# Graph attention in two layers on eight cores: the projection stage re-ordered, first exponents inside it, masks by a copy of their own, turned rows copied by ScalarE

## The diff under test

- The rows are loaded in five parts, not four. A pair's `project_v` follows its `project_y` at once, and not one pair later; the rows of pair p+2 are turned after it. VectorE does 7 small steps of statistics in each pair, not 8, at other places. The three late weights are scaled in pairs 5 to 7 (scales in pair 4), not 6 to 8.
- The exponents of chunks 0 and 1 (11 ScalarE instructions) are made in pairs 9 to 12, from score columns of the first 12 tiles that are ready after pair 7; the score row of strip 0 is spread through a free part of a PSUM bank in pair 8. `bound(0)` runs in pair 11, `bound(1)` after the last pair.
- The mask's adjacency is loaded straight into `mask1` by two more DMAs of GpSimd's queue, after chunk 10's load (416 columns of 26 tiles, cast to bf16). VectorE turns it into mask values in place, 2 tiles at a time, in 13 steps in strips 3 to 8.
- The 26 copies of turned rows go from VectorE to ScalarE.
- The scaled `v` tiles are made in chunks 0, 2, 3, 4 and not 0, 1, 2, 3.

```diff
-    X_PARTS = [(0, 4), (4, 10), (10, 16), (16, 26)]
+    X_PARTS = [(0, 4), (4, 10), (10, 16), (16, 22), (22, 26)]
-        LATE_HIGH = (6, 7, 8)
-        V_AT = {0: range(0, 8), 1: range(8, 14), 2: range(14, 20), 3: range(20, 26)}
+        LATE_HIGH = (5, 6, 7)
+        V_AT = {0: range(0, 8), 2: range(8, 14), 3: range(14, 20), 4: range(20, 26)}
+        SOON = CHUNKS[1][1] + 1
+        SOON_COLS = 8
+        EXP_AT = {9: (0, 0, 3), 10: (0, 3, 6), 11: (1, 6, 9), 12: (1, 9, 11)}
+        MASK_AT = {k: n for n, k in enumerate([k for k in range(3 * CPS, NK) if k % CPS < 2][:T // 2])}
...
     # GpSimd
-                    if k - AR < OWN_CHUNKS:
-                        pool.wait_ge(mask1_ok, k - AR + 1)
...
             for k in range(AR, NK):
                 load_adj(k)
+                if k == 2 * CPS:
+                    for n in range(UT):
+                        w = min(SW, OWN - n * SW)
+                        pool.dma_start(mask1[:, :, n * SW:n * SW + w], strips[n, :, :, 0:w]).then_inc(mask1_loaded, 16)
...
     # ScalarE, the pairs
             for p in range(PAIRS):
                 y_high(p)
-                if p + 2 < PAIRS:
+                if p == SOON_COLS:
+                    nc.scalar.activation(slb[:, 0:SW]..., y_banks(p)[:, :, D + 6:D + 6 + P], ACT.Copy).then_inc(slb0_ok, 1)
+                if p == 1:
+                    turned_high(2)
+                v_keep(p)
+                if 1 <= p < PAIRS - 2:
                     turned_high(p + 2)
-                if p >= 1:
-                    v_keep(p - 1)
                 if p in LATE_HIGH:
                     weight_high(EARLY + LATE_HIGH.index(p))
+                if p in EXP_AT:
+                    if p == min(EXP_AT):
+                        act.wait_ge(w_split, len(GROUPS))
+                        act.wait_ge(bcol_ok, 1)
+                        act.wait_ge(slb0_ok, 1)
+                    expo(*EXP_AT[p])
...
     # ScalarE, the chunks
+            columns()
             for k in range(NK + 4):
...
-                if k < NK:
+                if 2 <= k < NK:
                     expo(k)
...
+                if k % CPS == 2 and s >= 1:
+                    for i in tiles:
+                        turn_copy(i - UT)
...
     # VectorE, the pairs
-            rows_next = itertools.chain(x_stats(2), x_stats(3))
-            for _ in range(2):
-                next(rows_next)
+            rows_next = itertools.chain(x_stats(2), x_stats(3), x_stats(4))
             for p in range(PAIRS):
-                for _ in range(4):
-                    next(rows_next, None)
-                y_low(p)
-                if p + 2 < PAIRS:
-                    turned_low(p + 2)
-                for _ in range(4):
-                    next(rows_next, None)
                 if 1 <= p < 1 + len(LATE_HIGH):
                     vec.wait_ge(late_w_loaded, 16)
                     biggest_weight(EARLY + p - 1)
-                if p == LATE_HIGH[0] - 2:
+                if p == LATE_HIGH[0] - 1:
                     weight_scales(EARLY, len(GROUPS))
+                if p == SOON_COLS - 1:
+                    columns_soon(0, SOON)
+                for _ in range(2):
+                    next(rows_next, None)
+                y_low(p)
+                for _ in range(2):
+                    next(rows_next, None)
+                if p == 1:
+                    turned_low(2)
+                if 1 <= p < PAIRS - 2:
+                    turned_low(p + 2)
+                for _ in range(3):
+                    next(rows_next, None)
+                if p == SOON_COLS:
+                    v.tensor_scalar(bcol[:, 0:SOON], smt[:, 0:SOON, 4], -0.99, LN_K, ALU.mult, ALU.add).then_inc(bcol_ok, 1)
...
+                if p == PAIRS - 2:
+                    bound(0, None)
+            columns_soon(SOON, T)
...
+            bound(1, None)
...
     # VectorE, the chunks
-                if k < OWN_CHUNKS:
-                    w = min(SW, OWN - s * SW)
-                    v.tensor_scalar(mask1[:, a:z, s * SW:s * SW + w], a_ring[:, k % AR, 0:z - a, 0:w], MASKED, -MASKED, ALU.mult, ALU.add).then_inc(mask1_ok, 1)
...
-                if k % CPS == 2 and s >= 1:
-                    for i in tiles:
-                        turn_copy(i - UT)
+                if k in MASK_AT:
+                    if k == min(MASK_AT):
+                        vec.wait_ge(mask1_loaded, 16 * UT)
+                    m = mask1[:, 2 * MASK_AT[k]:2 * MASK_AT[k] + 2, :]
+                    v.tensor_scalar(m, m, MASKED, -MASKED, ALU.mult, ALU.add).then_inc(mask1_ok, 1)
...
     # TensorE, the pairs
                 project_y(p)
-                if p + 2 < PAIRS:
+                if p == 1:
+                    turn_pair(2)
+                project_v(p)
+                if 1 <= p < PAIRS - 2:
                     turn_pair(p + 2)
-                if p >= 1:
-                    project_v(p - 1)
-                if p == LATE_HIGH[0] - 3:
+                if p == LATE_HIGH[0] - 2:
                     pe.wait_ge(v_raw, p)
                     biggest_weights(acc[4], EARLY, len(GROUPS), amax_mm)
-            project_v(PAIRS - 1)
```

More of the change, by code:

```diff
@@ L188, in build @@
         nmx_ok, gbk_ok, cols_ok, ycols_ok, bcol_ok = sem("nmx_ok"), sem("gbk_ok"), sem("cols_ok"), sem("ycols_ok"), sem("bcol_ok")
-        sl_mm, slb_ok = sem("sl_mm"), sem("slb_ok")
+        sl_mm, slb_ok, slb0_ok, amax_read = sem("sl_mm"), sem("slb_ok"), sem("slb0_ok"), sem("amax_read")
         g_mm, g_hi, g_lo, nd_ok = sem("g_mm"), sem("g_hi"), sem("g_lo"), sem("nd_ok")
@@ L198, in build @@
         q_mm, q_hi, q_lo = sem("q_mm"), sem("q_hi"), sem("q_lo")
-        mask1_ok, rows_loaded, rows_ones = (sem(n) for n in ("mask1_ok", "rows_loaded", "rows_ones"))
+        mask1_ok, mask1_loaded, rows_loaded, rows_ones = (sem(n) for n in ("mask1_ok", "mask1_loaded", "rows_loaded", "rows_ones"))
         sc_mm, mx_ok = sem("sc_mm"), sem("mx_ok")
@@ L257, in build, with group_tiles @@
         V_UNDER_X = [min(T, under(WR * W_BYTES + r * X_BYTES, X_BYTES)) for r in range(XR)]
-        S_GROUPS = -(-T // 4)
+        S_GROUPS = -(-(T - UT) // 4)
+        SOON = CHUNKS[1][1] + 1
+        SOON_COLS = 8
+        EXP_AT = {9: (0, 0, 3), 10: (0, 3, 6), 11: (1, 6, 9), 12: (1, 9, 11)}
+        assert SOON <= 2 * SOON_COLS - 2 and EXP_AT[12][2] == CHUNKS[1][1]
+        def group_tiles(g):
+            return range(UT + 4 * g, min(T, UT + 4 * g + 4))
+        MASK_AT = {k: n for n, k in enumerate([k for k in range(3 * CPS, NK) if k % CPS < 2][:T // 2])}
         FIRST_OUT = {CPS * (s + 1) + 3: s for s in range(NS - 1)}
         SECOND_OUT = {CPS * (s + 1) + 4: s for s in range(NS - 1)}
-        OWN_CHUNKS = -(-OWN // SW) * CPS
+        MASKS = len(MASK_AT)
         Q_CHUNK = 4 * CPS + 4
@@ L368, in less_biggest @@
                 nc.gpsimd.tensor_tensor(sc[h][:, a:z], sc[h][:, a:z], off[h].unsqueeze(1).broadcast_to([P, z - a, WIDTH[h]]), ALU.add).then_inc(odd_sub_ok, 1)
-            pool.wait_ge(mask1_ok, OWN_CHUNKS)
+            pool.wait_ge(mask1_ok, MASKS)
             for n, (h, a, z) in enumerate(SCORES):
@@ L423, in turned_high, with spread, expo, turn_copy @@
                 nc.scalar.activation(ht[:, 0:KC, 2 * p * P:2 * (p + 1) * P], tr[p % 2][:, :].rearrange("p (k i) -> p k i", k=KC), ACT.Relu).then_inc(xt_hi, 1)
+            def spread(g):
+                act.wait_ge(sl_mm, g + 1)
+                a, w = group_tiles(g)[0] * P, len(group_tiles(g)) * P
+                nc.scalar.activation(slb[:, a:a + w], tr[g % 2][:, 0:w], ACT.Copy).then_inc(slb_ok, 1)
+            def expo(k, j0=None, j1=None):
+                s, a, z = chunk(k)
+                if k >= WR:
+                    act.wait_ge(part_lo, k - WR + 1)
+                elif V_UNDER_W[k]:
+                    act.wait_ge(v_lo, V_UNDER_W[k])
+                for j in range(a if j0 is None else j0, z if j1 is None else j1):
+                    nc.scalar.activation(w_ring[:, k % WR, j - a, :], slb[:, s * SW:(s + 1) * SW], ACT.Exp,
+                                         bias=bcol[:, j:j + 1], scale=-0.99).then_inc(exp_ok, 1)
+            def turn_copy(n):
+                act.wait_ge(turn_mm, n + 1)
+                nc.scalar.activation(ht[:, :, n * P:(n + 1) * P], tr16[n % 2][:, 0:4 * P].rearrange("p (q i) -> p q i", q=2 * KC),
+                                     ACT.Copy).then_inc(turn_out, 1)
             weight_high(G_GC)
@@ L431, in _ @@
                 y_high(p)
-                if p + 2 < PAIRS:
+                if p == SOON_COLS:
+                    nc.scalar.activation(slb[:, 0:SW].rearrange("p (u i) -> p u i", u=UT), y_banks(p)[:, :, D + 6:D + 6 + P],
+                                         ACT.Copy).then_inc(slb0_ok, 1)
+                if p == 1:
+                    turned_high(2)
+                v_keep(p)
+                if 1 <= p < PAIRS - 2:
                     turned_high(p + 2)
-                if p >= 1:
-                    v_keep(p - 1)
                 if p in LATE_HIGH:
```

(105 more changed lines are left out.)

## What the kernel has to compute

```python
def L0(x, adj, W_sa, a_sa, W_gcnb, b_gcnb, Wa, ba, Wb, bb):      # adj_a = adj_b = adj
    s = adj @ x
    attn_a = sigmoid(concat([s, x], 1) @ Wa.T + ba)
    attn_b = sigmoid(concat([s, x], 1) @ Wb.T + bb)
    h = x @ W_sa
    scores = (h @ a_sa[0, :256])[:, None] + (h @ a_sa[0, 256:])[None, :]
    e = where(adj != 0, exp(-leaky_relu(scores, 0.01)), 0.0)
    x_a = (e / (sum(e, axis=1) + 1e-5)) @ h
    x_b = adj @ (x @ W_gcnb) + b_gcnb
    return sigmoid(attn_a * x_a + attn_b * x_b)

def L1(x, adj, weight, bias, node_w, edge_w):
    node_att = softmax(x @ node_w, axis=0)
    h = x @ edge_w
    edge_att = softmax(where(adj > 0, h @ h.T, -9e15), axis=1)
    return adj * (node_att * edge_att) @ (x @ weight) + bias

# x (3327, 256), adj (3327, 3327), float32
h = maximum(layernorm(x), 0);  x = x + L0(h, adj, ...)
h = maximum(layernorm(x), 0);  x = x + L1(h, adj, ...)
```

## Baseline

| what | value |
|---|---|
| time, median of 3 (lowest, highest) | 486.0 us (485.52, 504.23) |
| profiled execution: its time / span of its slowest core | 485.51 us / 483.7 us |
| TensorE matmuls busy | 442.4 us, 91% |
| VectorE busy | 421.5 us, 87% |
| ScalarE busy | 346.2 us, 72% |
| GpSimd busy | 80.8 us, 17% |
| GpSimd's DMA queue (adjacency, software_dynamic) | 22.16 MB, 32.0% of 16 engines |
| granted TensorE clock, mean of the profiled core | 0.972 |
| TensorE from 130 to 400 us | busy throughout |

### One profiled run, no edit

The page is one execution under the profiler, slowest core; times in us unless marked ns, Lnnn a source line. Parts: engine busy times, 40 slices in busy tenths (PEclk is TensorE's granted clock), DMA queues, the critical chain, the costliest instruction groups (busy, mean ns, idle before and its releaser), DMA issues.

```text
span 483.7 us, 10464 instructions; the slowest of 8 cores (481.2 to 483.7 us)
## 1 busy us (share of the span) xinstructions
PE 442.4 (91%) x4059; PEld 383.0 (79%) x4059; DVE 421.5 (87%) x954; ACT 346.2 (72%) x674; POOL 80.8 (17%) x118
## 2 busy tenths in 40 slices
PE   8785999757899999999999999999999999983887
PEld 8664888646688888888888888888888888883665
DVE  1986255999899999999999999999999986889884
ACT  1232467999599888889898988898989833546580
POOL 1153210010112201001101010110101001448200
PEclk9978899989899999999999999999999999998899
DMA  7839000036255555555565656566556113700001
GB/s 219 241 43 145 14 2 1 2 54 89 33 83 102 86 93 95 99 86 100 87 110 79 121 70 122 77 109 88 101 88 103 25 45 109 211 10 1 1 0 37
DMA packets 31442, 38.47 MB, mean 80 GB/s; under 512 B 1920, under 2 KB 22304, under 8 KB 31392
## 3 DMA queue, kind: packets, MB, share of 16 engines
q0 software_dynamic: 9360, 22.16, 32.0%
q1 hardware_dynamic: 21264, 14.69, 10.9%
q10 hardware_dynamic: 768, 0.95, 0.8%
HBM read 56.11 MB, written 3.83 MB: 124 GB/s over the span
## 4 chain that ended last, share of the span: by engine, by line
PE 73%; DVE 19%; issue 3%; ACT 2%; DMA 2%; POOL 0%; DVEq 0%; ACTq 0%
PE acc L1223 28%; PE acc L1235 28%; PE acc L234 7%; PE acc L1352 4%; DVE work L845 3%; DVE work L1011 2%; DVE yv L763 2%; DVE work L989 2%; DMA work<-in_x 2%; DVE stats L682 1%; PE turn L1163 1%; PE turn L1132 1%; DVE mask L854 1%; DVE work L725 1%; DVE yv L1004 1%
## 5 line engine op out<-in xcount | busy, mean ns | idle before, releaser
L1235 PE MATMUL acc<-yv,work 128*128 128x257 f16 x1352 | 172.4, 276 | 10.1 <-DVE work L725 8.0
L1223 PE MATMUL acc<-yv,work 128*128 128x258 f16 x1352 | 170.1, 273 | 2.8 <-DVE mix L889 2.8
L1235 PEld LDWEIGHTS acc<-yv,work 128*128 128x128 f16 x1352 | 131.9, 98 | 31.5 <-DVE work L725 9.6
L1223 PEld LDWEIGHTS acc<-yv,work 128*128 128x128 f16 x1352 | 130.8, 97 | 21.4 <-DVE mix L889 3.1
L453 ACT ACTIVATE work<-work,bcol 128x256 f32<-128x256 f32 x338 | 141.7, 499 | 7.3 <-DVE work L725 7.0
L845 DVE SCALAR_TENSOR_TENSOR work<-work 128x512 f32<-128x512 f32 (+2 forms) x179 | 115.8, 650 | 2.7 <-ACT work L453 2.6
L725 DVE SCALAR_TENSOR_TENSOR work<-work 128x1280 f16<-128x1280 f16 (+1 forms) x65 | 100.0, 1539 | 2.9 <-ACT work L463 2.9
L463 ACT ACTIVATE work<-work 128x1280 f16<-128x1280 f32 (+1 forms) x65 | 84.8, 1305 | 7.0 <-DVE work L845 6.5
L328 POOL DMA_DIRECT2D work<-in_strips x65 | 34.9, 537 | 270.6 <-PE acc L1235 252.7
L234 PE MATMUL acc<-whi,ht 128*128 128x256 f16 (+2 forms) x224 | 44.6, 294 | 3.7 <-DVE wscale L742 3.0
L1352 PE MATMUL acc<-work 128*128 128x257 f16 (+1 forms) x208 | 27.3, 287 | 10.5 <-DVE work L1011 9.3
(11 more groups left out here) (164 smaller groups left out, 553.5 us busy)
## 6 DMA issues: line engine op xcount, KB each, us to landing
work<-in_strips POOLq DMA_DIRECT2D x52, 320.0 KB, 4.6
work<-in_strips POOLq DMA_DIRECT2D x13, 384.0 KB, 4.6
xin<-in_x SPq DMA_DIRECT2D x13, 256.0 KB, 3.4
work<-h_rows SPq DMA_DIRECT2D x2, 1536.0 KB, 12.0
h_rows<-hparts SPq DMA_DIRECT2D x13, 128.0 KB, 1.8
work<-in_x SPq DMA_DIRECT2D x2, 768.0 KB, 12.9
work<-in_x SPq DMA_DIRECT2D x1, 1280.0 KB, 14.9
h_rows<-whi SPq DMA_DIRECT2D x7, 128.0 KB, 2.0
```

Source lines behind the costliest of these rows:

```text
L1223: nc.tensor.matmul(bank_a(i)[:, 0:D + 2], a_ring[:, k % AR, j - a, c], yv[:, j, (Y_HI, Y_LO)[q], :], start=(j == 0 and q == 0), stop=(j == ...
L1235: mm = nc.tensor.matmul(bank_w(i)[:, 0:D + 1], x_ring[:, k % XR, q, j - a, c], yv[:, j, (V_HI, V_CROSS)[q], 0:D + 1], start=(j == 0 and q ...
```

## Measured

The edit saved 0.59% of the run time.

The kernel after takes 482.9 us (482.71 to 483.93, 4 runs) beside 486.23 us before (median of 4): ratio 0.9941, 95% interval 0.992 to 0.9962. One of the four runs before, of 504.23 us, was in a slower state of the chip and is left out of the ratio. So the kernel is faster by 0.6%, where 2% was forecast; 482.9 lies just inside the range.

A forecast was written before the change was run, and what follows sets the result against it. TensorE, busy without a gap from 130 to 400 us, was taken as the bound, so only earlier time counts: 486.0 - 5.5 - 3.7 + 0.5, about 477; with some slow clock regained 476.0 us, range 469.0 to 483.0.

The forecast's parts named there:

- The pairs: From 26 to 54 us, before the strips: a new order of VectorE's small steps wins 5.5 us of TensorE's idle and slow time.
- the sum: Whole kernel: 486.0 - 5.5 - 3.7 + 0.5, about 477 us; 476.0 us with some of the slow clock regained.
- The first strips: From 77 to 123 us, where TensorE waits for full ScalarE and VectorE: work taken off both wins 3.5 to 4 us.
- ScalarE's relief: From 77 to 123 us: eleven exponents leave ScalarE, 4.6 us less about 1 us of waiting; smaller than VectorE's relief.
- The mask's copy: GpSimd's queue ahead of chunk 11's loads: near 20 us, about covered by seven buffers, so 0 to 1 us lost.
- The way to a slower time: From 130 to 400 us: mask's copy starves adjacency ring, turned-row copies delay ScalarE, TensorE gets gaps and cold clock; about 490 us.
- The strips from the restart on: After TensorE restarts at 123 us: turned-row copies leave VectorE, masks come back, both under TensorE; no gain.

## Review

### Why the prediction was wrong

The change won 3.3 us and not 10. The main cause is that the mask's copy gave back 6.1 of the 10.0 us that TensorE was ahead when it restarted after the first mix: cut in pieces behind the ring's loads, with everything else kept, the kernel took 476.9 us and not 482.9. The second cause is the new place of the v tiles: put back one chunk earlier, alone, it took 478.0 us; both together 470.9 us, with before at 486.7 us beside them.

- **The pairs, forecast 5.5 us: the direction right, the size too small, by the clock.** The step said that VectorE's statistics came too early and held back the small steps that TensorE needs, so that a new order would win idle and slow time. Strip 0 does begin 9.8 us earlier (69.0 us, 78.8 before; medians of the cores), and before, TensorE's two longest stops from 30 to 54 us, 2.9 and 3.0 us, ended with such small steps of VectorE. But the new order has several parts, none was undone alone, and which of them won how much is not shown. The size missed the clock. TensorE had done the stretch from 26 to 54 us at a granted clock of 0.81 and 0.72; after the change it is 1.00, so from 26 to 42 us the same busy time (12.6 us, 12.9 before) holds 113 matmuls and transposes and not 90. Over the eight cores, idle time ahead of strip 0 fell by 5.5 us and busy time, for the same products, by 4.4 us. The idle time is about all that the 5.5 us hold; for the clock the sum added only about 1 us more.

- **The first strips, forecast 3.5 to 4 us: this step failed.** It took ScalarE's relief, the smaller of the two, as the gain, as if taking work off two full engines must shorten the stretch. The stretch kept its length (43.7 us, 43.9 before), because the change had also moved the v tiles, and the prediction did not look at what waits for them. ScalarE's split of a chunk overwrites the memory of the unscaled v tiles and so waits for VectorE's v tiles; with those made in the same round and not in the one before, the two engines took turns: 7.3 us a round, 1.7 us of it ScalarE's wait, where a round was 5.6 us in the kernel before. With the v tiles put back the stretch took 38.4 us, 5.5 less than before, so the relief was there and even larger than forecast: VectorE's share counts too, since the masks alone, taken off it in the kernel before, won 2.3 us.

- **The mask's copy, forecast 0 to 1 us: this step failed, and by the most.** The step said that the copy takes about 20 us of the queue ahead of the load of chunk 11 (the second chunk of strip 2), and that the ring of seven buffers about covers it. Its premise was near: by the page, the queue's share rose from 32.0% of 483.7 us to 37.1% of 481.0 us, which is 23.7 us of all 16 engines. The conclusion, that the ring covers it, was wrong. The load was issued at 106.9 us and landed at 133.3, 26.4 us later. VectorE, which needs the chunk well ahead of TensorE, wanted it at 125.1 us, 18.2 us after its issue, and stood 8.2 us. A load goes out only when TensorE is done with the chunk seven before, and VectorE works ahead of TensorE: seven buffers at TensorE's pace are not seven buffers for VectorE. TensorE then ran dry, 5.4 us in three gaps, and restarted at half clock (12 matmuls 2.76 us, 1.49 us at full clock). With the copy in pieces VectorE waited for no adjacency load, and the stage from the restart to the second layer took 282.7 us and not 289.0 (282.9 before). The Trainium skill, page "DMA: Bandwidth & Descriptors", section "Two DMAs through the same engine are not ordered", says that in one queue of one DMA engine the descriptors start in order; the trace agrees, as the load behind the copy took 26.4 us where the median is 4.5 us. The kernel before showed that its cover was short. The issue of the same load (GpSimd) and its first use (VectorE) are 21.2 us apart there, less than the 20 us of the forecast copy and the 4.6 us of a load together:

```profile
115.24 0.53 POOL L328 DMA_DIRECT2D work<-in_strips  x1 [2.86 <-PE acc L1235]
136.41 0.65 DVE L845 SCALAR_TENSOR_TENSOR work<-work 128x512 f32<-128x512 f32 x1
```

- **The way to a slower time**, at about 490 us, named this starving of the ring, but together with a ScalarE that the copies of turned rows make late in every strip. The first half happened, at 6 us and once; the second did not: from 165 to 404 us the lead stayed at 2.8 us, and with both repairs the strips took 282.3 us, 282.9 before, with all turned rows copied by ScalarE. The kernel before with the mask's copy in one block, and nothing else of the change but the mask steps that go with it, took 490.9 us, 4.3 us more than before.

- **The strips from the restart on, forecast at no gain from the work moved there:** right. With the late load gone they take what they took before, within 0.6 us.

### What to carry to other kernels

Before a block of transfers goes into the queue that feeds a ring, compare its time in the queue with how far the ring's earliest reader, not its last, is ahead of the loads (here 26.4 us against 18.2); cut it in pieces behind the ring's loads if that is short. When work is moved between rounds of two engines that hand over to each other, look up who overwrites or reads its memory in the same round: taking work off a full engine wins nothing if a wait takes its place. Count a stretch at half clock as a gain of its own when idle time ahead of it goes.

### What the runs showed of the hardware that was not expected

The mask's copy was dearer for its bytes than the ring's loads. The ring's 22.16 MB took 32.0% of 483.7 us, 7.0 us for each MB (all 16 engines); the added 2.76 MB took 23.7 us, 8.6 us for each MB. It has 6,688 packets more for it (16,048 less 9,360), 413 bytes each in the mean, where the ring's have 2,368; packets under 512 B went from 1,920 to 5,296. The records of the single packets (profiled core, time of each packet, 16 engines) split this by size: the copy's 3,328 packets of 512 B took 8.3 us for each MB and its 3,328 of 320 B took 10.9, beside 7.0 for the ring's packets of 2,560 B; with the copy in pieces it was 7.7, 9.5 and 7.1. The Trainium skill, page "DMA: Bandwidth & Descriptors", section "Specifications", gives 512 B as the least transfer for full rate; the trace agrees in direction, the 320 B packets being the dearest, but at 512 B the copy was still above the ring. No run here varied the packet size alone.

26 small copies in place of two cost no time that can be seen, though GpSimd, which issues them, was busy for 19.97 of the 45 us from 110 to 155 us and not 7.19 (the two large copies were issued ahead of these 45 us, in 3.0 us).
